# Seven landing slots in a statistics stage, and per-image copies moved from VectorE to ScalarE in a quantised convolution with a Fourier layer

### Which function is being tuned?

```python
def _gn(v, G=16, eps=1e-5):
    g = v.reshape(B_, G, C_ // G, H_, W_)
    m = jnp.mean(g, axis=(2, 3, 4), keepdims=True)
    s = jnp.var(g, axis=(2, 3, 4), keepdims=True)
    return ((g - m) / jnp.sqrt(s + eps)).reshape(v.shape)

def _L0_conv_ref(x, weight, bias):        # 3 x 3, int8-valued, 32 -> 32 channels
    qx, sx = _quantize_per_tensor(x)      # round(x * 127 / max|x|), over the whole tensor
    qw, sw = _quantize_per_tensor(weight)
    out = conv(qx, qw, padding=1)
    return out * (sx * sw / (127 * 127)) + bias.reshape(1, -1, 1, 1)

def _L1_conv_ref(x, R_real, R_imag):      # keep 32 x 16 modes, mix the channels, go back
    xc = jnp.fft.rfft2(x, norm='ortho')[:, :, ix, :16]
    y = jnp.einsum('ijab,ejab->eiab', R, xc)
    return jnp.fft.irfft2(out_f, s=(512, 512), norm='ortho')   # out_f: y at those modes, else 0

x = x + _L0_conv_ref(_gn(x), weight, bias)
x = x + _L1_conv_ref(_gn(x), R_real, R_imag)
```

### What does the change do?

The first stage gets seven landing slots: the four in `ring` and one each in `vbuf`, `mixb` and `x2`, which that stage doesn't otherwise use. The convolution stage's first loads wait for the groups that now last use those parts of `ring`. `rows_copied` moves from VectorE to ScalarE: the odd ones stand before ScalarE's first two copies of an iteration, the even ones after its squares. The later steps of an image move to later iterations: ScalarE's `h_copied` from 5 to 6 and `root` from 8 to 12, TensorE's `dc_first` from 6 to 7, `spread` from 7 to 9 and `spectra` from 9 to 12, VectorE's `sums` from 6 to 8, `variance` from 7 to 11 and `spectrum` from 9 to 14. The loops run to T + 20 instead of T + 15.

```diff
+        NGS = 7
         def gslot(k):
-            return ring[:, k * FT:(k + 1) * FT]
+            return ring[:, k * FT:(k + 1) * FT] if k < 4 else (vbuf, mixb, x2)[k - 4][:, 0:FT]
...
             for n in range(NT):
-                if n >= 4:
-                    sp.wait_ge(s_sq, n - 3)
+                if n >= NGS:
+                    sp.wait_ge(s_sq, n - NGS + 1)
...
             for t in range(SL):
                 if t % 2 == 0:
-                    sp.wait_ge(s_sq, NT - 3 + t // 2)
+                    sp.wait_ge(s_sq, max(n for n in range(NT) if n % NGS == t // 2) + 1)
                 load(t)
...
+            def rows_copied(b, n):                        # ScalarE; VectorE's is removed
+                act.wait_ge(s_vt, 8 * b + n + 1)
+                act.activation(vt[:, :, 4 * n:4 * n + 4, :],
+                               bank(7).rearrange("p (c g k) -> p g c k", c=4, g=8), ACT.Copy).then_inc(s_vte, 1)
...
-                if small and j == 5:
+                if small and j == 6:
                     h_copied(b)
+                if small and 1 <= j < 5:
+                    rows_copied(b, 2 * j - 1)
                 if 4 <= i and i - 4 < T:
                     turned(i - 4, 0)
                     turned(i - 4, 1)
                     squared(i - 4)
+                if small and j < 4:
+                    rows_copied(b, 2 * j)
+                if 4 <= i and i - 4 < T:
                     turned(i - 4, 2)
                     turned(i - 4, 3)
-                if small and j == 8:
+                if small and j == 12:
                     root(b)
...
-                if small and 1 <= j < 5:                  # VectorE
-                    rows_copied(b, 2 * j - 1)
                 if i < T:
                     quantise(i)
-                if small and j < 4:
-                    rows_copied(b, 2 * j)
-                if small and j == 6:
+                if small and j == 8:
                     sums(b)
-                if small and j == 7:
+                if small and j == 11:
                     variance(b)
-                if small and j == 9:
+                if small and j == 14:
                     spectrum(b)
...
-                if small and j == 6:                      # TensorE
+                if small and j == 7:
                     dc_first(b)
-                if small and j == 7:
+                if small and j == 9:
                     spread(b)
-                if small and j == 9:
+                if small and j == 12:
                     spectra(b)
```

More of the change, by code:

```diff
@@ L151, in build @@
         s_rl = sem("r_landed")
-        s_g_in = [sem(f"group_landed{k}") for k in range(4)]
+        s_g_in = [sem(f"group_landed{k}") for k in range(NGS)]
         s_cols = sem("group_column_sums_done")
@@ L223, in _ @@
             for n in range(NT):
-                if n >= 4:
-                    sp.wait_ge(s_sq, n - 3)
+                if n >= NGS:
+                    sp.wait_ge(s_sq, n - NGS + 1)
                 for c in range(GC):
-                    sp.dma_start(gslot(n % 4)[:, c * FC:(c + 1) * FC], x_chan[GC * n + c]).then_inc(s_g_in[n % 4], 16)
+                    sp.dma_start(gslot(n % NGS)[:, c * FC:(c + 1) * FC],
+                                 x_chan[GC * n + c]).then_inc(s_g_in[n % NGS], 16)
             def load(t):
@@ L311, in squares @@
                     act.wait_ge(s_max, n - 1)
-                act.activation(sqs[:, n % 2], gslot(n % 4), ACT.Square, bias=st(1, n),
+                act.activation(sqs[:, n % 2], gslot(n % NGS), ACT.Square, bias=st(1, n),
                                accum_out=st(2, n)).then_inc(s_sq, 1)
@@ L365, in _ @@
             scaled(0)
-            for i in range(T + 15):
+            for i in range(T + 20):
                 b, j = divmod(i - (TB + 5), TB)
@@ L562, in combine @@
                                                op0=ALU.mult, op1=ALU.add).then_inc(s_ev, 1)
[L564 to L567, removed]
             def sums(b):
@@ L677, in column_sums @@
             def column_sums(n):
-                pe.wait_ge(s_g_in[n % 4], (n // 4 + 1) * 32)
+                pe.wait_ge(s_g_in[n % NGS], (n // NGS + 1) * 32)
                 if n >= 4:
@@ L682, in column_sums @@
                     g = j % 4
-                    last = mm(bank(n % 4)[32 * g:32 * g + 32, :], negm_s[:], gslot(n % 4)[:, j * HW:(j + 1) * HW],
+                    last = mm(bank(n % 4)[32 * g:32 * g + 32, :], negm_s[:], gslot(n % NGS)[:, j * HW:(j + 1) * HW],
                               start=(j < 4), stop=(j >= 4))
```

### Where does the old version spend its time?

The page is one execution under the profiler, slowest core; times in us unless marked ns, Lnnn a source line. Parts: engine busy times, 40 slices in busy tenths (PEclk is TensorE's granted clock), DMA queues, the critical chain, the costliest instruction groups (busy, mean ns, idle before and its releaser), DMA issues.

```text
span 3777.3 us, 81588 instructions
## 1 busy us (share of the span) xinstructions
PE 3106.2 (82%) x33145; PEld 1541.2 (41%) x33145; DVE 3256.8 (86%) x3336; ACT 2350.9 (62%) x3443; POOL 823.0 (22%) x1040
## 2 busy tenths in 40 slices
PE   5565566569999999999999999878888888888886
PEld 1111111136666666666666666543222222222222
DVE  5878878799999998999999998669888888888887
ACT  5777777768888787878888888643333333333332
POOL 0000000035455454545455454300000000000000
PEclk7767666689999999999999999989999999999998
DMA  9999999999999999999999999749999999999998
GB/s 359 366 359 356 357 361 365 357 250 356 336 319 347 306 354 295 352 306 345 324 332 334 317 346 301 279 170 427 427 427 427 427 427 427 427 423 422 421 421 370
DMA packets 342540, 1352.55 MB, mean 358 GB/s; under 512 B 45792, under 2 KB 47040, under 8 KB 243808
## 3 DMA queue, kind: packets, MB, share of 16 engines
q1 hardware_dynamic: 223104, 811.13, 60.0%
q0 software_dynamic: 82272, 268.58, 19.8%
q10 hardware_dynamic: 36864, 268.45, 16.9%
HBM read 811.10 MB, written 536.87 MB: 357 GB/s over the span
## 4 chain that ended last, share of the span: by engine, by line
DMA 39%; DVE 34%; PE 14%; issue 6%; ACT 5%; SPq 1%; POOL 0%; DVEq 0%; ACTq 0%
DMA out<-ring 19%; DVE ring L561 12%; DMA ring<-in_x 11%; DMA ring<-x_scratch 9%; DVE area L543 6%; ACT area L312 4%; PE ps L721 4%; DVE area L538 4%; PE ps L683 4%; DVE area L547 3%; DVE ring L658 3%; PE ps L732 2%; DVE area L556 2%; PE ps L742 1%; DVE mixb L566 1%
## 5 line engine op out<-in xcount | busy, mean ns | idle before, releaser
L288 POOL DMA_DIRECT2D x_scratch<-ring x1024 | 817.0, 804 | 1596.9 <-DVE ring L561 1574.1
L868 PE MATMUL ps<-x,gj_s 128*128 128x512 bf16 x3072 | 773.6, 406 | 217.2 <-DVE ring L658 216.2
L721 PE MATMUL ps<-area,wq 128*32 128x512 bf16 x12264 | 764.8, 383 | 51.0 <-DVE ring L561 33.7
L658 DVE TENSOR_TENSOR ring<-ps,ring 128x1024 f32<-128x1024 f32 x512 | 603.0, 1219 | 162.5 <-DMA ring<-x_scratch 159.2
L561 DVE SCALAR_TENSOR_TENSOR ring<-ps,sc,ring 128x1024 f32<-128x1024 f32 x512 | 634.2, 1278 | 19.7 <-PE ps L721 12.6
L683 PE MATMUL ps<-ring,negm_s 128*32 128x512 f32 x2048 | 391.4, 905 | 313.4 <-DMA ring<-in_x 313.4
L337 ACT ACTIVATE area<-ps 128x512 f32<-128x512 f32 x1024 | 553.2, 595 | 116.2 <-PE ps L732 115.2
L868 PEld LDWEIGHTS ps<-x,gj_s 128*128 128x128 bf16 x3072 | 294.8, 103 | 773.9 <-DVE ring L658 442.8
L732 PE MATMUL ps<-id_s,ring 128*128 128x128 f32 x4096 | 561.3, 280 | 16.2 <-ACT area L337 14.1
L466 DVE TENSOR_REDUCE stat<-area 128x1 f32<-128x4096 f32 x128 | 559.1, 4410 | 7.1 <-ACT area L312 7.0
L344 ACT ACTIVATE area<-ring,qtab 128x2048 bf16<-128x2048 f32 x256 | 513.1, 2004 | 0.0
(11 more groups left out here) (123 smaller groups left out, 2006.3 us busy)
## 6 DMA issues: line engine op xcount, KB each, us to landing
ring<-in_x SPq DMA_DIRECT2D x256, 1024.0 KB, 7.9
ring<-in_x SPq DMA_DIRECT2D x1024, 256.0 KB, 6.9
x_scratch<-ring POOLq DMA_DIRECT2D x1024, 256.0 KB, 6.6
ring<-x_scratch SPq DMA_DIRECT2D x256, 1024.0 KB, 11.7
out<-ring ACTq DMA_DIRECT2D x256, 1024.0 KB, 25.3
ring<-in_rt SPq DMA_DIRECT2D x1, 4096.0 KB, 15.2
area<-in_gj SPq DMA_DIRECT2D x1, 768.0 KB, 4.7
eh_s<-in_eh SPq DMA_DIRECT2D x1, 128.0 KB, 2.0
```

The source lines that it names most:

```text
L288: pool.dma_start(x1_rows[b, m, r], xslot(t % SL)[32 * r:32 * r + 32, :].rearrange("p (g w) -> p g w", g=4)).then_inc(s_x_out[t % SL], 16)
L658: nc.vector.tensor_tensor(half, ps[0][:, hj * 2 * HW:(hj + 1) * 2 * HW], half, ALU.add).then_inc(s_add, 1)
L721: last = mm(ps[0][32 * cg:32 * cg + 32, HW * g:HW * g + HW], wq[:, (3 * a + dw) * C:(3 * a + dw + 1) * C], src[:, 1 + dw:1 + dw + HW], sta ...
L868: last = mm(bank(j), gj_s[:, (j * 3 + v) * 128:(j * 3 + v + 1) * 128], (z12, z12, z13)[v][:, k % 2], start=(v == 0), stop=(v == 2))
```

### What were the times without the change?

| what | value |
|---|---|
| median of three runs | 3774.03 us |
| the profiled execution's own time | 3779.11 us |
| its span in the profile | 3777.3 us |
| first stage, up to the last group's squares | about 0 to 765 us |
| convolution stage, up to the last combine | about 780 to 2418 us |
| third stage | to the end |
| VectorE busy over the span | 3256.8 us (86%) |
| TensorE matmuls busy | 3106.2 us (82%) |
| ScalarE busy | 2350.9 us (62%) |

### What was predicted before the run?

The prediction took transfers with a queue running dry to bound the first stage and VectorE the convolution stage. From 3774 us it subtracted 90 and 45 us, giving 3639 us, range 3600 to 3695.

### What happened to the run time?

Faster: a run takes 3.2% less time than it did.

The kernel after takes 3657.24 us, the median of four runs (3654.27 to 3660.51), against 3778.31 us for the kernel before (four runs, 3768.83 to 3788.16). The ratio is 0.968, with a 95% interval from 0.9651 to 0.9708. The forecast was 3639 us, with a range of 3600 to 3695.

What follows compares the result with a forecast made beforehand.

Steps and rivals of the forecast that it cites:

- the rate of the first fill: First stage: with three more slots, reads could approach the 426 GB/s of the start, against 354 GB/s in steady state.
- The rival: First stage: the read rate stays at 354 GB/s however deep the queue; part of the slower case, chance of slower 0.02.
- The size of the gain: First stage: 0.7 us saved per group, cut from 1.0 because VectorE was near its limit; 90 us over 128 groups.
- The reason: First stage: the sync queue runs dry waiting for squares to free a slot, 433.2 us of 500; three more slots fill it.
- the waits vanish: Convolution stage: nearly all of VectorE's 4.8 us of waits per image saved; with the copies 6.4 us, 45 for seven images.
- A third of the copies' 5.5 us per image: Convolution stage: moving eight copies per image from VectorE to ScalarE saves a third of their 5.5 us.
- The other limit feared: Convolution stage: ScalarE, 84% busy already, becomes late for the scaling and turns; 28 iterations with copies take 1.3 us longer each.
- The way to slower: Both stages: reads stay at 354 GB/s and copies make ScalarE late, ending near 3810 us; chance of slower 0.02.

### Why was the prediction right, and where its terms were off?

The main cause of the 121 us is the first stage: with the landing slots alone the kernel takes 3677.53 us, and the first scaling comes at 677.4 us in place of 780.0. The convolution part alone, with four slots, takes 3764.59 us, 0.5% less than before. The time of 3657.24 us lay inside the forecast range of 3600 to 3695. That it came within 18 us of the 3639 forecast is partly luck, because two errors had opposite signs: 13 us too little in the first stage, 27 us too much in the convolution stage. Either of them alone would still have left it inside the range.

**That the reads could go at the rate of the first fill was right.** The forecast took 426 GB/s from the first microseconds, when all slots are filled at once, and set it against 354 GB/s in steady state. The stage then ran at 421 GB/s throughout. The rival was that 354 GB/s is what the chip gives. The Trainium skill, page "HBM Reference", section "Specifications (TRN2)", gives about 358 GB/s as the effective share of a core, and about 425 GB/s for a core that streams alone; here, with one core running, the 421 GB/s are near the second, and the 354 GB/s of before had another cause.

**The size of the gain was too small: 90 us forecast, 102.7 measured.** The mis-sized term is 0.7 us a group, cut down from 1.0 because VectorE looked near its limit at 4.79 us a group. From the first group's column sums to the last's, 127 groups apart, the kernel before took 5.80 us a group (15.62 to 752.84 us) and the kernel after 5.00 (15.26 to 650.44), so the term was 0.80 us, and 128 times that is about the 102.7 us. The stretch that gave 1.0 was one of the slower ones of before (354 GB/s, 5.92 us a group), and VectorE was no limit: with its maximum taken over half of each group only, it was 53% busy, and the rate stayed at 421 GB/s.

**The reason was half right.** The forecast said that the queue ran dry for want of slots, and read that from the sync queue's waits for a free one, 433.2 us of 500. That row proves nothing: with seven slots the queue waits as much, 374.6 us of 450, since a full ring waits for its next free slot whatever the limit is. The sign was the short landing, 8.0 us at the median, against 20.9 with seven slots; the step is a small one, for 421 GB/s were reached with landings of 10.6 us (five slots) and 9.9 us (four slots, mean first). And slots weren't scarce by themselves. They were held too long: the program had the next group's sums ahead of a group's mean, so a slot that landed at 396.99 us stayed full 14.2 us, past the next group's landing. With the mean first and only four slots it was 8.6 us, and the first scaling came at 676.4 us; with five slots in the old order it came at 677.2. Either cure is enough, and the sixth and seventh slot bring nothing.

**In the convolution stage the step that failed is that the waits vanish: 45 us forecast, 17.6 measured.** The forecast took VectorE for the limit, at 190.46 us busy of 200, and counted its waits at an image's small steps as gains. Those did go, 41 us of them (19.2, 14.3 and 7.4). But the same row of the kernel before has TensorE at 192.13 us, no less full, and what TensorE does for an image's end stands in a few iterations: eight turns, a height transform of 3.65 us in one lump, spectra of 2.2 us in another. VectorE's waits for the convolution before its combine rose from 8 to 62 us. Moving the steps alone gained 13.4 us of stage, moving the copies alone 5.8.

The starts of the combines show where it went. Over seven images, the iterations in which copies stood fell from 241.9 to 218.5 us, and the two in which the group sums and the variance stood before from 120.5 to 92.2; but the one behind the height transform rose from 42.0 to 58.8 us, and the seven that follow those two, with the spectra, from 327.1 to 343.6 (7.6 us of that is the sums' and the variance's own work, which stands there now). Cutting TensorE's two lumps in four gained another 22 us of stage (1619.4 to 1597.4 us), about half of it idle time inside the spectra (11.4 to 0.8 us), and leaving out most of the transposes of the turns gained 12 to 16 us (to 1603.1). So TensorE's steps took back what VectorE gained.

**A third of the copies' 5.5 us per image was too much as well.** Over seven images that is 13 us; the move alone gained 5.8 us of stage, 9.8 us of the total. It did shorten the iterations with copies, from 241.9 to 216.8 us over seven images, more than the forecast; but VectorE then came earlier to the height transform and waited there, 16.6 us more. The other limit feared, ScalarE, wasn't one: when ScalarE copied each turned bank a second time, 29 us more of its busy time in all, the stage grew by only 9 to 13 us, so ScalarE had time in hand.

**The way to slower did not open.** It needed a read rate that stays at 354 GB/s and copies that make ScalarE late; the first is refuted by the 421 GB/s, the second by the second copy, and by iterations with copies that got shorter.

### What carries over to other kernels?

When a ring of landing buffers limits the transfers, look first at how long a buffer stays full and why: here an instruction order that made each buffer wait for the next landing cost as much as the missing buffers, and no wait row named it. Work moved off the busiest engine is worth little where another is as full (here 192.13 us of 200 against 190.46); before counting the first one's waits as gains, look which engine releases the instruction behind them, and what that engine does in one lump. Lumps on a nearly full engine are better cut up, but not finer than what runs side by side.

### What did the runs show of the hardware that was not expected?

Two f32 matmuls with 64-column weights into different halves of the PSUM partitions took 1.08 us together, and one of them alone 1.07 us. Cutting the height transform into single matmuls therefore doubled its cost, 30.2 to 60.0 us busy; with it, and the spectra cut finer too (2.6 us more), the stage was 13.6 us longer (1597.4 to 1611.0 us).

In the kernel after, TensorE sat idle 2.48 us in the middle of the first image's spectra, with no wait on record. Such gaps of up to 4.2 us came four times in seven images, 11.4 us in all; the kernel before had five, 6.0 us in all. The records of the transfers show what they go with: each of these nine gaps ended 1.2 to 1.4 us after a transfer of 16384 bytes, of the profile's kind "instruction", had landed (the first at 979.97 us, and TensorE went on at 981.34). So TensorE most likely waited for more of its program; no run varied this. In two kernels with the spectra in four parts this line's gaps came to 0.8 and 2.4 us, with eight parts to none. In the kernels with the spectra in one lump they differ from 5.3 to 11.4 us, and so may account for much of the 4 us by which equal stages differ.
